# W2 of a tile's expert staged beside its W1, single table reads on SyncE, and a new order of loads and statistics

## The edit

W2 leaves SBUF as a whole; its 512 columns of the tile's expert become part of the staged load, so a stage buffer grows from 646 to 1158 columns (323 KB to 579 KB per tile), and PE uses no register. SyncE reads one table value ahead of each load, and its order is new: stage loads 0 to 2, then rows and stages in turn, stages 8 to 12 ahead of or between the eight padding stores, and from tile 12 on the rows of s ahead of the stage of s+1. `early_table` runs one step of attention later, between that step's `route_pick` and `route_slot`; the hats of tiles 0 and 1 stand ahead of the last `residual`; in layer 1 `route_score` stands later than before; `later_counts` stands ahead of `route_columns`; the statistics of x in layer 0 run in steps 0 to 2. PE makes two times three products whose result nobody reads (`fill_time`) ahead of `turn_queries(1, 0)`.

```diff
@@ -36,7 +36,8 @@
     SEQ = W // S
     FC = F // P
     ST = TILES + E - 1
-    SW = F + FC + 2 + D
+    W2C = F + FC + 2 + D
+    SW = W2C + F
     KW = S + E
     VW = D + E + 1
     REGION = TILES + 1
@@ -203,14 +202,19 @@
         def tiles_of(g):
             return slice(g * GT, (g + 1) * GT)
 
+        def stats_in_step(l, i):
+
+            first, each = ((3, 2), (2, 3))[l]
+            return range(min(first + each * i, G), min(first + each * (i + 1), G))
+
         def batch_after(g):
 
             return next((b for b, (t0, t1) in enumerate(BATCHES) if t1 == (g + 1) * GT), None)
 
-        def load_table(eng, table, s0, top_value):
+        def load_table(eng, table, s0, count, top_value):
 
             return nc.values_load_multi_w_load_instructions(
-                table[0:1, s0:s0 + CHUNK], engines=[eng.engine], min_val=0, max_val=top_value,
+                table[0:1, s0:s0 + count], engines=[eng.engine], min_val=0, max_val=top_value,
                 skip_runtime_bounds_check_because="the tile table is clamped by a min on the chip")[1]
 
 
@@ -232,39 +236,26 @@
             for g in range(2, G):
                 load_x(0, g)
                 load_ctx(g)
-            for l in range(2):
-                sp.dma_start(W2[l][:, :], t[f"W2_{l}"]).then_inc(s_w2[l], 16)
             sp.wait_ge(s_const, N_CONST)
             for l in range(2):
                 sp.dma_start(sorted_rows[l][DUMMY * P:(DUMMY + 1) * P, :], pad_rows[:, :]).then_inc(s_dummy, 16)
 
-            def fill_pads(l):
-
-                sp.wait_ge(s_toti, l + 1)
-                ends = nc.values_load_multi_w_load_instructions(
-                    tot_i[0:1, 0:E], engines=[sp.engine], min_val=0, max_val=E * REGION * P - P,
-                    skip_runtime_bounds_check_because="an expert holds at most TOK rows")[1]
-                for e in range(E):
-                    sp.dma_start(sorted_rows[l][bass.ds(ends[e], P), :], pad_rows[:, :]).then_inc(s_fill, 16)
-
             def mlp(l):
-                experts, blocks = {}, {}
+
+                def wait_table(s):
+                    sp.wait_ge(s_eid, 2 * l + (1 if s < CHUNK else 2))
 
                 def load_stage(s):
-                    if s % CHUNK == 0:
-                        sp.wait_ge(s_eid, 2 * l + min(s // CHUNK, 1) + 1)
-                        for k, value in enumerate(load_table(sp, eid, s, E - 1)):
-                            experts[s + k] = value
+                    wait_table(s)
+                    expert = load_table(sp, eid, s, 1, E - 1)[0]
                     if l == 1 or s >= NS:
                         sp.wait_ge(s_yb, l * ST + s - NS + 1)
-                    sp.dma_start(stage[s % NS][:, :], t[f"EX_{l}"][bass.ds(experts[s] * P, P), :]
+                    sp.dma_start(stage[s % NS][:, :], t[f"EX_{l}"][bass.ds(expert * P, P), :]
                                  ).then_inc(s_stage[s % NS], 16)
 
                 def load_rows(s):
-                    if s % CHUNK == 0:
-                        sp.wait_ge(s_eid, 2 * l + min(s // CHUNK, 1) + 1)
-                        for k, value in enumerate(load_table(sp, blk, s, DUMMY)):
-                            blocks[s + k] = value
+                    wait_table(s)
+                    block = load_table(sp, blk, s, 1, DUMMY)[0]
                     if s == 0:
                         for i in range(4):
                             sp.wait_ge(s_sc[i], 16 * (l + 1) * BATCHES[EARLY][1] // 4)
@@ -275,18 +266,30 @@
                         sp.wait_ge(s_dummy, 32)
                     if s >= NR:
                         sp.wait_ge(s_done[(s - NR) % NO], 16 * uses(l, s - NR, NO))
-                    sp.dma_start(rows[s % NR][:, :], sorted_rows[l][bass.ds(blocks[s] * P, P), :]
+                    sp.dma_start(rows[s % NR][:, :], sorted_rows[l][bass.ds(block * P, P), :]
                                  ).then_inc(s_row[s % NR], 16)
 
-                for s in range(NS):
+                def fill_pad(e):
+                    end = load_table(sp, tot_i, e, 1, E * REGION * P - P)[0]
+                    sp.dma_start(sorted_rows[l][bass.ds(end, P), :], pad_rows[:, :]).then_inc(s_fill, 16)
+
+                for s in range(3):
                     load_stage(s)
                 for s in range(NR):
                     load_rows(s)
-                fill_pads(l)
-                for s in range(NS, ST):
-                    load_stage(s)
-                    if NR <= s + 2 < ST:
-                        load_rows(s + 2)
+                    if s + 3 < NS:
+                        load_stage(s + 3)
+                load_stage(NS)
+                load_stage(NS + 1)
+                sp.wait_ge(s_toti, l + 1)
+                for e in range(E):
+                    fill_pad(e)
+                    if e % 2 and NS + 2 + e // 2 < CHUNK:
+                        load_stage(NS + 2 + e // 2)
+                for s in range(NR, ST):
+                    load_rows(s)
+                    if s + 1 < ST:
+                        load_stage(s + 1)
 
             def all_done(l):
                 for i in range(NO):
@@ -375,11 +378,8 @@
                     pow_a(1, 0)
                     pow_a(1, 1)
                 for i in range(G):
-                    if l == 0 and 3 <= i + 2 < G:
-                        pow_a(0, i + 2)
-                    if l == 1 and i < 2:
-                        for g in range(2 + 3 * i, 5 + 3 * i):
-                            pow_a(1, g)
+                    for g in stats_in_step(l, i):
+                        pow_a(l, g)
                     b = batch_after(i - 1)
                     if b is not None:
                         pow_b(l, b)
@@ -799,45 +799,44 @@
                     dve.wait_ge(s_S, n(l, i))
                     dve.reduce_max(nmx[:, tiles_of(i)], pS3[:, :, 0:S], X_AXIS, negate=True).then_inc(s_max, 1)
                     b = batch_after(i - 1)
+                    if l == 1 and batch_after(i - 2) is not None:
+                        route_score(1, batch_after(i - 2))
                     if i >= 1:
                         dve.wait_ge(s_x1, n(l, i - 1))
                         ready = stats_b(l, i - 1)
                         if b is not None:
                             after(ready)
                             route_pick(l, b)
+                        if b == EARLY + 1:
+                            early_table(l)
                     if (l, i) == (0, 0):
-                        stats_a(0, 3)
                         gate_columns(1)
                         value_bias(1)
                     if l == 0 and i + 1 < G:
                         evict_v(0, i + 1)
                     if b is not None:
                         route_slot(l, b)
-                    if l == 0 and 4 <= i + 3 < G:
-                        stats_a(0, i + 3)
-                    if l == 1 and i < 2:
-                        for g in range(2 + 3 * i, 5 + 3 * i):
-                            stats_a(1, g)
+                    for g in stats_in_step(l, i):
+                        stats_a(l, g)
                     if i + 2 < G:
                         shift_a(l, i + 2)
                     if b is not None:
                         route_columns(l, b)
+                    if i == G - 1:
+                        make_hat(l, 0)
+                        make_hat(l, 1)
                     residual(l, i)
-                    if b == EARLY:
-                        early_table(l)
-                    if b is not None and l == 1:
-                        route_score(l, b)
+
+            def make_hat(l, s):
+                at = l * ST + s
+                r = rows[s % NR]
+                dve.wait_ge(s_row[s % NR], 16 * uses(l, s, NR))
+                if at >= 3:
+                    dve.wait_ge(s_rt, at - 2)
+                dve.tensor_scalar(hat[s % 3][:, :], r[:, 0:D], r[:, C1:C1 + 1], r[:, C0:C0 + 1],
+                                  ALU.subtract, ALU.mult).then_inc(s_hat, 1)
 
             def mlp(l):
-
-                def make_hat(s):
-                    at = l * ST + s
-                    r = rows[s % NR]
-                    dve.wait_ge(s_row[s % NR], 16 * uses(l, s, NR))
-                    if at >= 3:
-                        dve.wait_ge(s_rt, at - 2)
-                    dve.tensor_scalar(hat[s % 3][:, :], r[:, 0:D], r[:, C1:C1 + 1], r[:, C0:C0 + 1],
-                                      ALU.subtract, ALU.mult).then_inc(s_hat, 1)
 
                 def make_rT(s):
                     at = l * ST + s
@@ -861,7 +860,7 @@
                         residue = x2b[s % 2][:, :]
                         dve.tensor_scalar(residue, r[:, 0:D], r[:, C2:C2 + 1], r[:, C3:C3 + 1], ALU.mult, ALU.subtract)
                     dve.wait_ge(s_y, at + 1)
-                    dve.tensor_tensor(yb[s % 2][:, :], pO[:, s % 2, 0:D], stage[s % NS][:, F + FC + 2:SW], ALU.add
+                    dve.tensor_tensor(yb[s % 2][:, :], pO[:, s % 2, 0:D], stage[s % NS][:, F + FC + 2:W2C], ALU.add
```

(38 more changed lines are left out.)

## The program it belongs to

```python
x = x + tanh(g_xattn[0]) * xattn0(layernorm(x), ctx, ctx)
x = x + tanh(g_ffn[0])   * ffn0(layernorm(x))   # argmax over 8 centroids; relu(xn @ w1.T + b1) @ w2.T + b2, times sigmoid
x = x + tanh(g_xattn[1]) * xattn1(layernorm(x), ctx, ctx)
x = x + tanh(g_ffn[1])   * ffn1(layernorm(x))   # argmax over 8 gates; gelu(x @ w1 + b1) @ w2 + b2, times softmax score
# per expert: w1 is 128 x 512, w2 is 512 x 128
```

## The kernel as it stood

| what | before |
|---|---|
| profiled execution | 348.31 us |
| its span | 346.4 us |
| PE busy | 283.4 us (82%) |
| DVE busy | 226.6 us (65%) |
| POOL busy | 181.0 us (52%) |
| ACT busy | 175.3 us (51%) |
| mean granted TensorE clock | 0.923 |
| moved by DMA | 53.62 MB |

### Its profile

One profiled execution on the slowest core, in us unless ns is written; L12 is line 12 of the kernel. 1 busy time (PEld: TensorE's weight loads), 2 busy tenths in 40 slices (PEclk: granted clock), 3 DMA queues, 4 the chain that ended last, 5 costly groups with the idle time before them and its releaser, 6 DMA issues.

```text
span 346.4 us, 8107 instructions
## 1 busy us (share of the span) xinstructions
PE 283.4 (82%) x2200; PEld 242.6 (70%) x2200; DVE 226.6 (65%) x1034; ACT 175.3 (51%) x556; POOL 181.0 (52%) x200
## 2 busy tenths in 40 slices
PE   7798857675979699879987989695598878998990
PEld 6766635455978699779974555454398867998990
DVE  4478858887775677547766796677868235564541
ACT  3458655442645355435506667553367434654650
POOL 2253386888675435335523254676752754454453
PEclk9589999987999999989996999988879989999996
DMA  7992010195285974966135000117534578778700
GB/s 222 354 430 77 10 53 18 43 327 146 66 256 162 312 212 132 271 193 199 31 99 145 2 0 33 39 44 257 188 95 129 174 216 289 214 218 270 234 31 0
DMA packets 39963, 53.62 MB, mean 155 GB/s; under 512 B 5707, under 2 KB 26321, under 8 KB 39664
## 3 DMA queue, kind: packets, MB, share of 16 engines
q1 hardware_dynamic: 35088, 43.78, 41.3%
q0 software_dynamic: 4544, 8.93, 7.3%
q10 hardware_dynamic: 288, 0.40, 0.5%
HBM read 42.84 MB, written 11.16 MB: 156 GB/s over the span
## 4 chain that ended last, share of the span: by engine, by line
PE 44%; DVE 21%; DMA 9%; issue 9%; POOL 6%; ACT 4%; SPq 4%; POOLq 1%; DVEq 0%; ACTq 0%
PE bank L1104 17%; PE pO L1119 15%; DVE ROW L717 4%; POOL sorted_rows L369 4%; DMA sorted_rows<-ROW,slot 3%; PE pO L1003 3%; DMA stage<-in_EX_dram 2%; SPq L212 2%; PE bank L1094 2%; DVE bnA L617 2%; DVE bnB L632 2%; PE pO L1040 2%; PE bank L936 1%; ACT xn L467 1%; ACT hT L529 1%
## 5 line engine op out<-in xcount | busy, mean ns | idle before, releaser
L529 ACT ACTIVATE hT<-bank,stage 128x128 f32<-128x128 f32 x312 | 88.6, 369 | 84.4 <-PE bank L1104 83.7
L1104 PE MATMUL bank<-rT,stage 128*128 128x128 f32 x624 | 89.7, 291 | 8.1 <-DVE rT L851 4.4
L1104 PEld LDWEIGHTS bank<-rT,stage 128*128 128x128 f32 x624 | 81.9, 205 | 10.7 <-DVE rT L851 5.7
L1119 PE MATMUL pO<-W,hT 128*128 x624 | 83.6, 279 | 6.9 <-ACT hT L529 6.9
L369 POOL DMA_INDIRECT sorted_rows<-ROW,slot x64 | 63.3, 989 | 42.8 <-issue 20.2
L1119 PEld LDWEIGHTS pO<-W,hT 128*128 128x128 f32 x624 | 77.0, 195 | 7.6 <-issue 7.6
L399 POOL DMA_INDIRECT x_rows<-ob,rows x39 | 37.8, 970 | 39.8 <-DVE ob L869 33.0
L399 POOL DMA_INDIRECT out_dram<-ob,rows x39 | 37.9, 972 | 33.3 <-DVE ob L869 29.0
L467 ACT ACTIVATE xn<-X,nmA,rA 128x128 f32<-128x128 f32 x64 | 26.3, 483 | 16.7 <-DVE nmA L627 16.7
L839 DVE TENSOR_SCALAR hat<-rows 128x128 f32<-128x128 f32 x78 | 27.8, 356 | 10.5 <-DMA rows<-sorted_rows 10.3
L318 POOL TENSOR_TENSOR rA<-pinA,minus_half 128x4 f32<-128x4 f32 x16 | 16.4, 1022 | 31.2 <-DVE pinA L622 31.2
(11 more groups left out here) (161 smaller groups left out, 389.9 us busy)
## 6 DMA issues: line engine op xcount, KB each, us to landing
stage<-in_EX_dram SPq DMA_DIRECT2D x78, 323.0 KB, 4.0
rows<-sorted_rows SPq DMA_DIRECT2D x78, 72.0 KB, 2.7
W<-in_W_dram SPq DMA_DIRECT2D x2, 2048.0 KB, 13.5
X<-in_x_dram SPq DMA_DIRECT2D x8, 256.0 KB, 6.2
ctxT<-in_ctxT_dram SPq DMA_DIRECT2D x8, 256.0 KB, 6.3
X<-x_rows SPq DMA_DIRECT2D x8, 256.0 KB, 5.3
sorted_rows<-pad_rows SPq DMA_DIRECT2D x18, 72.0 KB, 7.5
sorted_rows<-ROW,slot POOLq DMA_INDIRECT x64, 2.5
```

The costliest lines, as they stand in the source:

```text
L529: ins = act.activation(hT[s % 3][:, part], pH[s % 3][:, part], func, bias=stage[s % NS][:, F + c:F + c + 1])
L1104: ins = pe.matmul(pH[s % 3][:, part], stage[s % NS][:, part], rT[s % 3][:, :], start=True, stop=True)
L1119: ins = pe.matmul(pO[:, s % 2, 0:D], hT[s % 3][:, c * P:(c + 1) * P], W2[l][:, bass.ds(experts[s] * F + c * P, P)], start=c == 0, stop=c = ...
```

## Timing with the edit

Run time went up by 4.7%.

The changed kernel takes 363.7 us (median of four runs, 359.73 to 367.72) against 347.2 us for the kernel before: 1.047 times, 95% interval 1.031 to 1.064. It is slower. The profiled execution is the slowest of the four, 367.72 us, and its start is disturbed: the load of x that heads its chain landed at 8.50 us, that of before at 4.27.

The account below looks back on a forecast made before the run. PE was taken to set the expert stages' pace at 1.9 us per tile, with DMA level at 1.8 to 2.0. Terms -10, -4, -4, -3 and +7 gave about -14: 334 us, 8 in 10 between 326 and 344.

Parts of the forecast that it names:

- The failed step: Expert stages: added DMA traffic costs 7 us, from tiles at about 2.0 us in each layer's last 26 and slower starts.
- PE's table reads: Tiles 0, 13 and 26 of both layers: removing PE's reads of 13 values and their gaps saves about 10 us.
- SyncE's: Tiles 13 and 26: single reads no longer hold up the loads behind a 13-value read, saving 4 us.
- earlier starts: Before each expert stage: DVE's 2.7 us table, one step later, no longer delays routing; about 2 us per stage, 4 us.
- stalls at the padding and the last scatter: At padding and last scatter: a gain of 3 us, given only in the sum.
- 1 us per layer: Start of each expert stage: rows and stages now share the queue, costing 1 us per layer.
- The other side: Last 26 tiles, both layers: wide loads reach about 290 GB/s, 2.5 us per tile, 30 us lost; slower by over 2%: 0.05.

## Looking back

### Why the prediction of a faster kernel was wrong

The forecast was 334 us against 348.7, and the changed kernel took 363.7.

**The main cause: the bytes of W2.** With the changed order of everything, but the staged loads at their old 323 KB instead of 579, the kernel took 337.8 us, 0.968 times the kernel before; with the bytes it takes 1.047 times. The difference is about 27 us, give or take 6. The forecast allowed 7 us for it: 5 in the last 26 tiles of the two layers, 2 at their starts. The failed step is this term, and it failed in two ways.

- *It was a rate and no latency.* The forecast divided the bytes of a tile by 369 to 402 GB/s, two good stretches of the trace before, and found 1.8 to 2.0 us, level with PE's 1.9. But a row load of unchanged size landed in 4.5 us instead of 2.7, and in 3.2 with the new order and the old bytes. The new order made that latency count. The rows of tile s were asked for directly behind the staged load of s, which waits for the output of tile s-8; that output stands on VectorE behind the hat of tile s-3. So three tiles cost one round of waits, 5.9 and 8.0 us in two rounds of the trace, and the last 25 tiles took 2.28 and 2.12 us each. With the rows two tiles further ahead, five tiles to a round, and the same bytes, they took 2.10 and 1.96, and the kernel 354.4 us, 1.015 times the kernel before. In the traces this took 8.4 of the 12.9 us that the bytes cost in these tiles, so the loop was the larger part there; the 4.6 us left are about the 5 of the forecast. The Trainium skill, "DMA: Bandwidth & Descriptors", section "Queues, rings and completion order", says that on each DMA engine descriptors are consumed in ring order, and that SyncE has one ring on each. The trace fits this, with row loads that land later behind larger loads; no run shows whether it was the ring order or the shared rate that made them late.
- *It was counted over the last 26 tiles almost alone.* Between the two traces with and without the bytes lie 29.7 us: 12.9 in tiles 13 to 38 of the two layers, 7.2 in tiles 0 to 13 and 9.6 at the two starts. Of these 9.6, 3.9 lie ahead of layer 0's first staged load, where the bytes can do nothing. Three staged loads ran while the last scatters that gate the first rows were landing: from the first staged load to the first row request it is 9.3 and 10.1 us with the bytes and 7.8 and 6.8 without. In tiles 0 to 13 VectorE waited 9.4 and 9.3 us for rows with the bytes and 5.6 and 4.5 without.

**The gains were real, and half of what was forecast.** The forecast added up 21 us of gains: 10 for PE's table reads, 4 for SyncE's, 4 for earlier starts, and 3 for stalls at the padding and the last scatter, a term that stands in its sum and is derived nowhere. Without the added bytes all of them together gave about 11 us. So of the 30 us between forecast and measurement 20 are the bytes and 10 are gains that did not come. By the traces, without the bytes, tiles 13 to 38 took 48.0 and 49.0 us instead of 55.2 and 51.1, 9.2 us less, with PE busy nearly throughout; tiles 0 to 13 took 3.8 us less in both layers; and the stretches ahead of tile 0 took 2.8 us more. How the gain divides among single reads, PE's missing reads and the order of the loads, no run shows. With only W2 moved into the staged load and PE's reads gone, and nothing else changed, the kernel took 356.2 us, 1.023 times the kernel before: the bytes cost more than PE's reads in the old order also, through later first row requests (14.2 and 14.1 us behind the first staged load, 11.7 and 12.0 before) and late staged loads (21.4 us of waits on VectorE, 9.9 before).

**The earlier start did not come.** The forecast gave 4 us for the table's later place. Without the bytes the first row request did come sooner, 0.8 us in layer 0 (79.32 us from the start of the execution instead of 80.15) and 2.4 us in layer 1 (75.6 us behind layer 0's tile 38 instead of 78.0). But tile 0's first product then came 6.6 and 6.8 us after the request, where it was 3.6 and 3.7 (7.0 and 7.0 in the changed kernel). The forecast put 1 us per layer on this. Rows and staged loads alternate, so the rows of tile 1 are asked for 1.8 us after those of tile 0, and the transposed tile 0 stands behind the hat of tile 1 on VectorE. With the rows of tiles 0 to 3 asked for together, the first product came 4.7 and 4.6 us after the request, and the kernel took 359.0 us, 1.036 times the kernel before. The place of the hats ahead of the residual costs 1.3 to 1.5 us at this point and nothing that can be told in the whole: with it undone the kernel took 364.6 us.

**No effect was found elsewhere.** The statistics of x moved forward push batch 0's power on GpSimd from 33 to 43 us, which looks alarming in the trace; with them put back the kernel took 362.5 us, 1.041 times the kernel before (1.035 to 1.046), the same within the intervals, since the steps behind that power then take 6.4 us longer. An effect of up to 2% could hide in these intervals. The spare products were not tried alone.

**The other side was seen, and priced too lightly.** The strongest way to a slower kernel was put at 356 us, and slower by over 2% at one chance in twenty. Its mechanism was wide loads that reach only 290 GB/s, and its 30 us in place of the 7 add up to 358 rather than 356. The changed kernel ran at 313 GB/s over 60 us of layer 0, which looks near, but that rate was no ceiling: with the rows further ahead the same loads ran at 359 GB/s in a stretch of layer 0. The loop kept DMA waiting, and the loss reached over the starts and first tiles also.

What stays open: with the rows further ahead, layer 0 still ran at 2.10 us per tile, at 359 GB/s in a stretch with a full DMA share, while layer 1 reached 1.96. VectorE waited there for staged loads, 11.1 us. Each waits for the output of the tile eight before it, since there are eight buffers; whether that wait or the rate of DMA held layer 0 was not separated, and more buffers were not tried. Nor was the cause of the late rows in tiles 0 to 13.

### What to carry to other kernels

When a change trades an instruction's time for DMA bytes, price the bytes twice: as a rate, over every stretch in which the loads run and not over the steady one alone, and as latency for every small load that shares the queue. Then follow the waits of the in-order issuer and the in-order consumer in a circle, and count how many tiles one round covers; the time of a round (landing, issue and the work on the consumer, 5.9 and 8.0 us here) divided by that number (three) is the least time per tile that the loop allows. Where two streams of loads share an issuer, let the small one that is needed first run several tiles ahead.

### What was not expected of the hardware

- A table value read alone costs 0.27 us on SyncE, against 2.71 us for 13 (0.21 each): single reads are nearly as cheap per value. While the 13 values are read nothing else is issued, and the loads behind stand for as long. With two reads per tile, the two loads are issued 0.83 us apart instead of 0.53.
- A busy DMA share near 1 does not say that DMA is at its limit: a share of 0.95 went with 313 GB/s in the changed kernel, and 1.01 with 359 GB/s in the run with the rows further ahead, with the same loads.
